# A decoder layer in float32: the last turns of both attentions' pipelines written out without units past the last

**Profile.** How to read it: one execution, slowest core, us unless ns; L and a number is a source line. 1 busy time by engine, 2 the same in 40 slices (tenths; PEclk the granted TensorE clock), 3 DMA queues, 4 the chain that set the end, 5 groups by cost and what they waited for, 6 DMA issues and landing times. The chain is left out here.

```text
span 1775.3 us, 42504 instructions
## 1 busy us (share of the span) xinstructions
PE 1666.2 (94%) x15058; PEld 1394.9 (79%) x15058; DVE 1347.5 (76%) x2416; ACT 1225.2 (69%) x4093; POOL 786.1 (44%) x1180
## 2 busy tenths in 40 slices
PE   3699999999999999999999999849999999999898
PEld 1378888888888888888888888737888888888686
DVE  2278888888888888888888888745776776776776
ACT  1278888878888878888878888746666666666210
POOL 0366666666666666666676666531110110110210
PEclk9899999999999999999999999968999999999899
DMA  2011111101111111011101110040000000000000
GB/s 106 31 46 45 40 34 45 45 30 45 45 45 36 39 45 45 30 45 45 45 30 45 45 45 30 31 176 39 1 0 0 0 0 0 0 0 0 9 16 24
DMA packets 16607, 61.14 MB, mean 34 GB/s; under 512 B 2104, under 2 KB 6336, under 8 KB 15552
## 3 DMA queue, kind: packets, MB, share of 16 engines
q1 hardware_dynamic: 16576, 60.75, 10.2%
HBM read 58.65 MB, written 2.10 MB: 34 GB/s over the span
## 5 line engine op out<-in xcount | busy, mean ns | idle before, releaser
L510 PE MATMUL bank<-x_high,w_high 128*128 (+1 forms) x532 | 228.0, 429 | 11.3 <-issue 5.8
L510 PE MATMUL bank<-x_high,w_low 128*128 (+1 forms) x532 | 209.7, 394 | 0.0
L510 PE MATMUL bank<-x_low,w_high 128*128 (+1 forms) x532 | 209.6, 394 | 0.0
L809 DVE SCALAR_TENSOR_TENSOR w_chan<-bank,head_weights,w_chan 128x504 f32<-128x504 f32 (+2 forms) x198 | 144.2, 728 | 42.3 <-ACT w_chan L683 42.2
L421 POOL TENSOR_TENSOR w_low<-head_weights,w_high 128x1024 fp32r<-128x1024 f32 x67 | 160.8, 2400 | 5.4
L809 DVE SCALAR_TENSOR_TENSOR v_chan<-bank,head_weights,v_chan 128x504 f32<-128x504 f32 (+2 forms) x201 | 146.2, 728 | 17.2 <-ACT v_chan L683 14.7
L446 POOL TENSOR_TENSOR wdec<-w_chan,expDneg 128x512 f32<-128x512 f32 x66 | 85.0, 1288 | 161.8 <-ACT w_chan L735 161.8
L809 DVE SCALAR_TENSOR_TENSOR q_chan<-bank,head_weights,q_chan 128x504 f32<-128x504 f32 (+2 forms) x198 | 144.0, 728 | 2.3
L809 DVE SCALAR_TENSOR_TENSOR k_chan<-bank,head_weights,k_chan 128x504 f32<-128x504 f32 (+2 forms) x198 | 143.6, 725 | 2.1 <-ACT k_chan L683 2.1
L683 ACT ACTIVATE q_chan<-bank,head_weights 128x512 f32<-128x512 f32 x66 | 45.4, 687 | 125.5 <-PE bank L510 125.5
L510 PEld LDWEIGHTS bank<-x_high,w_high 128*128 128x128 f32 x532 | 101.3, 190 | 25.7 <-issue 6.7
(11 more groups left out here) (257 smaller groups left out, 5598.7 us busy)
## 6 DMA issues: line engine op xcount, KB each, us to landing
head_weights<-in_w_heads SPq DMA_DIRECT2D x67, 648.5 KB, 3.9
x_all<-in_x SPq DMA_DIRECT2D x1, 2048.0 KB, 8.6
Wo<-in_Wo SPq DMA_DIRECT2D x1, 2048.0 KB, 10.4
prep_raw<-in_xWq SPq DMA_DIRECT2D x2, 1024.0 KB, 7.1
prep_Wo<-in_xWo SPq DMA_DIRECT2D x2, 1024.0 KB, 9.9
experts<-in_experts SPq DMA_DIRECT2D x1, 2048.0 KB
out<-x_all SPq DMA_DIRECT2D x16, 128.0 KB, 1.7
prep_raw<-in_xWk SPq DMA_DIRECT2D x1, 1024.0 KB, 8.2
```

The source lines that it names most:

```text
L510: last = pe.matmul(bank[:], weights[par][:, cols], inputs[:, turn, kk, :], start=(kk + i == 0), stop=(kk == KH - 1 and i == 2))
L809: dve.scalar_tensor_tensor(out=d3[:, :, shift:T], in0=x3[:, :, 0:T - shift], scalar=weights[:, c:c + 1], in1=d3[:, :, shift:T], op0=ALU.mu ...
```

**Old kernel.**

| | before |
| --- | --- |
| time, median of 3 executions | 1775.43 us (1774.72 to 1776.04) |
| profiled execution, its own time | 1777.11 us |
| span of the profile | 1775.3 us |
| TensorE busy | 1666.2 us (94%) |
| VectorE busy | 1347.5 us (76%) |
| ScalarE busy | 1225.2 us (69%) |
| GpSimd busy | 786.1 us (44%) |
| first attention, start of the additions of its 4 groups, first and last | 367.4 and 1146.2 us |
| gap from the flag to the block behind the first attention | 1148.0 to 1156.9 us |
| second attention, start of the additions of its 16 pairs, first and last | 1245.8 and 1645.0 us |

**Reference program.**

```python
def short_conv(x, w):                      # 4 taps along the tokens, then silu
    ...
q = short_conv(h @ Wq, cq); k = short_conv(h @ Wk, ck)
v = short_conv(h @ Wv, cv); w = l2norm(short_conv(h @ Ww, cw))
g = log_sigmoid(h @ Wf1 @ Wf2); beta = sigmoid(h @ Wb)
def step(carry, xs):
    Sk = Sk * exp(g_t) + k_t * (b_t * w_t)
    Sv = Sv * exp(g_t) + (b_t * w_t) * v_t
    a = softmax(q_t . Sk * SCALE)
    o_t = a . Sv
...
o = o * rsqrt(mean(o * o) + EPS) * norm_w * sigmoid(h @ Wg1 @ Wg2 + bg2)
x = x + o @ Wo
...
q = rmsnorm(h @ Wq, gq); k = rmsnorm(ctx @ Wk, gk); v = ctx @ Wv
x = x + softmax(q . k * scale) . v @ Wo
...
gates = softmax over the top 2 of (h @ gate_w.T)
x = x + sum over experts of gates * (h @ expert_w + expert_b)
```

**Change tried.** The loops end earlier, and the last turns are written out with an argument `left`, the number of units that are still to come in the turn: steps of a unit past the last are left out on every engine. In the first attention the last group has a loop of its own for its first 12 turns, and its last 4 turns are written out; GpSimd's splitting of inputs at the start of the last group is left out, the loads of weights past the last unit too, and the copy of `f1` becomes a multiplication by ones in that loop. In the second attention the last 8 turns are written out. Waits on steps that no longer happen are cut to the last unit. ScalarE's steps in both attentions and the rest of VectorE's, not shown, are guarded in the same way.

```diff
         def done(n):

-            return n + 1 + PRIMED
+            return (min(n, UNITS - 1) if isinstance(n, int) else n) + 1 + PRIMED

         def run_units(body, eng, group_start=None, group_end=None):

             body(-3, None, 1, live=1)
             body(-2, None, 0, live=2)
             body(-1, None, 1, live=3)
-            with eng.Fori(0, GROUPS) as g:
+            with eng.Fori(0, GROUPS - 1) as g:
                 if group_start is not None:
                     group_start(g)
                 with eng.Fori(0, H // 2) as j:
@@ -333,6 +333,17 @@
                         body(g * H + j * 2 + par, j * 2 + par, par)
                 if group_end is not None:
                     group_end(g)
+            with eng.Fori(GROUPS - 1, GROUPS) as g:
+                if group_start is not None:
+                    group_start(g, last=True)
+                with eng.Fori(0, H // 2 - 2) as j:
+                    for par in range(2):
+                        body(g * H + j * 2 + par, j * 2 + par, par, left=LIVE + 1)
+            g = GROUPS - 1
+            for h in range(H - 4, H):
+                body(g * H + h, h, h % 2, left=min(LIVE, H - h))
+            if group_end is not None:
+                group_end(g)

         def pairs(t):
             return t[:].rearrange("p (q c) -> p q c", q=NP)
...
-            with sp.Fori(0, UNITS // 2) as m:
+            with sp.Fori(0, UNITS // 2 - 1) as m:
...
                     load(n + 2, (n + 2) % H, par)
-            sp.wait_ge(S["gate_x"], done(UNITS))
-            sp.wait_ge(S["gx"], done(UNITS))
-            sp.wait_ge(S["hbias_s"], done(UNITS))
-            sp.wait_ge(S["convq3"], done(UNITS))
-            sp.wait_ge(S["convk3"], done(UNITS))
-            sp.wait_ge(S["convv3"], done(UNITS))
-            sp.wait_ge(S["convw3"], done(UNITS))
-            sp.wait_ge(S["w_low_s"], done(UNITS))
-            load(UNITS + 2, 2, 0)
...
-            def split_Wo_low(n, par):
+            def split_Wo_low(n, par, alone=False):
+                if alone:
+                    pool.wait_ge(S["Wo_high_s"], done(n))
                 pool.tensor_tensor(Wo_low[:], Wo[:, bass.ts(n % H, HID)], Wo_high[:], ALU.subtract).then_inc(S["Wo_low_s"], 1)
...
-            def keep_f1(n, par):
+            def keep_f1(n, par, last=False):
                 pool.wait_ge(consts_set, 8)
                 pool.wait_ge(S["gx"], done(n - 1))
-                pool.tensor_copy(f1[:], f1T[:, bass.ts(n // H, G)]).then_inc(S["f1_s"], 1)
+                cols = bass.ts(n // H, G)
+                if last:
+                    by_seq = "p (s t) -> p s t"
+                    pool.tensor_tensor(f1[:].rearrange(by_seq, s=NS), f1T[:, cols].rearrange(by_seq, s=NS),
+                                       ones[:].unsqueeze(1).broadcast_to([P, NS, T]), ALU.mult).then_inc(S["f1_s"], 1)
+                else:
+                    pool.tensor_copy(f1[:], f1T[:, cols]).then_inc(S["f1_s"], 1)
...
-            def group_start(g):
+            def group_start(g, last=False):
+                if last:
+                    return

                 pool.wait_ge(consts_set, 8)
                 pool.wait_ge(S["xq"], done(g * H - 1))
                 split_inputs(g + 1, (g + 1) % 2)

-            def body(b, h, par, live=LIVE):
+            def body(b, h, par, live=LIVE, left=LIVE):
                 other = 1 - par
-                if live > 2:
+                if live > 2 and left > 1:
                     sum_extremes(b + 1, other)
                 if live > 3:
                     sum_y(b, par)
-                weights_there(b + 3, other)
+                if left > 3:
+                    weights_there(b + 3, other)
                 if live > 3:
                     split_Wo_high(b, par)
-                split_weights(b + 3, other)
+                if left > 3:
+                    split_weights(b + 3, other)
                 if live > 3:
-                    split_Wo_low(b, par)
-                if live > 1:
+                    split_Wo_low(b, par, left < LIVE)
+                if live > 1 and left > 2:
                     halve_bias(b + 2, par)
                 if live > 3:
                     o_high_part(b, par)
                     o_low_part(b, par)
-                keep_f1(b + 3, other)
-                if live > 1:
+                if left > 3:
+                    keep_f1(b + 3, other, left > LIVE)
+                if live > 1 and left > 2:
                     decay_w(b + 2, par)
                     square_w(b + 2, par)
-                if live > 2:
+                if live > 2 and left > 1:
                     square_Z(b + 1, other)
-                if live > 1:
+                if live > 1 and left > 2:
                     coefficients(b + 2, par)

             split_inputs(0, 0)
...
+            def body(b, h, par, live=LIVE, left=LIVE):
                 other = 1 - par
-                if live > 2:
+                if live > 2 and left > 1:
                     turn_wdec(b + 1, other)
                     turn_v(b + 1, other)
-                if live > 1:
+                if live > 1 and left > 2:
                     project_k(b + 2, par)
-                if live > 2:
+                if live > 2 and left > 1:
                     score_product(b + 1, other)
-                if live > 1:
+                if live > 1 and left > 2:
                     project_q(b + 2, par)
-                if live > 2:
+                if live > 2 and left > 1:
                     turn_score(b + 1, other)
                 if live > 3:
                     turn_o(b, par)
-                if live > 1:
+                if live > 1 and left > 2:
                     gate_product(b + 2, par)
                     decays_chan(b + 2, par)
-                project_v(b + 3, other)
-                if live > 2:
+                if left > 3:
+                    project_v(b + 3, other)
+                if live > 2 and left > 1:
                     turn_probs(b + 1, other)
                 if live > 3:
                     project_out(b, par)
-                project_w(b + 3, other)
-                if live > 2:
+                if left > 3:
+                    project_w(b + 3, other)
+                if live > 2 and left > 1:
                     probs_wdec(b + 1, other)
-                decay_logits(b + 3, other)
-                if live > 1:
+                if left > 3:
+                    decay_logits(b + 3, other)
+                if live > 1 and left > 2:
                     key_query(b + 2, par)
                     sum_w(b + 2, par)
-                if live > 2:
+                if live > 2 and left > 1:
                     outputs(b + 1, other)

             run_units(body, pe, group_start=group_start)
             pe.wait_ge(far_s, 3)
-            pe.wait_ge(S["gate_s"], done(UNITS + 1))
-            pe.wait_ge(S["o_tok_s"], done(UNITS + -1))
-            pe.wait_ge(S["ssq_s"], done(UNITS + -1))
+            pe.wait_ge(S["gate_s"], done(UNITS - 1))
+            pe.wait_ge(S["o_tok_s"], done(UNITS - 1))
+            pe.wait_ge(S["ssq_s"], done(UNITS - 1))
             pe.transpose(bank3[0:1, 0:P], far_any[:], ident).then_inc(far_turned, 1)
...
-            def body(b, h, par, live=LIVE):
+            def body(b, h, par, live=LIVE, left=LIVE):
                 other = 1 - par
-                if live > 1:
+                if live > 1 and left > 2:
                     conv_w1(b + 2, par)
-                if live > 2:
+                if live > 2 and left > 1:
                     keep_wdec(b + 1, other)
-                if live > 1:
...
             run_units(body, dve, group_end=group_end)
...
         def done(n):

-            return n + 1 + PRIMED
+            return (min(n, UNITS - 1) if isinstance(n, int) else n) + 1 + PRIMED
...
             body(-1, -1, live=3)
-            with eng.Fori(0, UNITS // (2 * QUADS)) as m:
+            with eng.Fori(0, UNITS // (2 * QUADS) - 1) as m:
                 for u in range(2 * QUADS):
                     body(m * (2 * QUADS) + u, u)
+            for u in range(2 * QUADS):
+                b = UNITS - 2 * QUADS + u
+                body(b, u, left=min(LIVE, UNITS - b))
...
-            def body(b, u, live=LIVE):
+            def body(b, u, live=LIVE, left=LIVE):
                 ahead = u + 3
-                if ahead % QUADS == 0:
+                if ahead % QUADS == 0 and (not isinstance(b, int) or (b + 3) // QUADS + 1 < PAIRS):
                     pair, buf = (b + 3) // QUADS + 1, (ahead // QUADS + 1) % 2
                     pool.wait_ge(S["q_x"], done(b + 3 - 1))
                     split_pair(pair, buf)
                 if (u + 1) % QUADS == 0:
                     pair, buf = (b + 1) // QUADS + 1, ((u + 1) // QUADS + 1) % 2
                     pool.wait_ge(S["pc_early_x"], done(b))
-                    keep_ctx(pair, buf)
+                    if not isinstance(b, int) or (b + 1) // QUADS + 1 < PAIRS:
+                        keep_ctx(pair, buf)
```

(104 more changed lines are left out.)

**Estimate beforehand.** It took unused units' work to delay both attentions' ends, the first's turns being bound by TensorE. Gains of 15.4 + 8.3 = 23.7 us, less 0.7 for the clock, gave 1752.4 us, range 1748 to 1758.

**Effect.** New time over old: 0.9908, so faster.

| | before | after |
| --- | --- | --- |
| time, median of 4 executions | 1775.45 us (1774.72 to 1776.04) | 1759.24 us (1757.56 to 1760.40) |
| ratio | | 0.9908 (0.9891 to 0.9925) |
| span of the profile | 1775.3 us | 1756.4 us |

The kernel became 16.2 us faster, some 7 us less than the 23 us of the forecast. The two profiled executions lie 18.9 us apart, since the one of before was among the longer ones of its kernel and the one of after among the shorter.

A forecast was written before the change was run, and what follows sets the result against it.

The forecast's parts named there:

- turn before the last: First attention: keeps one softmax chain and one projection, about 12.3 of its 16.04 us, and gives 3.7 us.
- split of inputs at the last group's start: First attention: GpSimd no longer splits inputs past the last group; of ScalarE's 3.51 us idle, about 2.1 come back.
- third turn from the end: First attention: this turn is held by VectorE and gives only 1.6 us.
- last output product to the addition: First attention's end: 16.3 us pass where one unit's chain needs near 8, so about 8 us are gained.
- second attention's last turns: Second attention's end: 5.2 us at the last unit's projection and some 3.1 in the two turns before, 8.3 us.
- taken back by the clock: Thinned turns: matmuls at a lower granted clock take back 0.7 us of the gain.
- what bounded each place: Ends of both attentions: units that nothing uses are still computed and delay the last additions; removing them gives 23.7 us.
- The chain of one unit: First attention's end: squares and norm 2.3, scaling, transpose and gating 2.0, split 1.9, projection 1.5, near 8 us.
- the last unit's projection: Second attention's end: it started behind six projections and transposes for units past the last; freeing it gives 5.2 us.
- the two turns ahead of it: Second attention: they shed some 3.1 us, since the last unit's softmax chain no longer queues behind dropped work.
- the rival: Written-out turns: three entries into new code each stall 9 us, adding 27 us, time 1779 us; slower given 0.02.

**Why the gain was 16 us and not 23.**

The main cause: the forecast charged 0.7 us for matmuls at a lower clock, and the clock cost 4.5 us in the first attention alone. In the traced execution of the changed kernel TensorE's granted clock fell from 1.00 to 0.50 (from 2.4 to 1.2 GHz) at 1117 us, in the turn before the last, which had lost most of its matmuls, and stayed low for the 18.5 us to the group's addition. With 49 matmuls of zeros added in TensorE's idle places of that attention's last three turns the clock stayed at 1.00, the addition came 4.3 us earlier (1131.3 instead of 1135.7), and the kernel took 1754.4 instead of 1759.2 us.

Point by point, each term with the time that it gave in the traced executions. "Clock kept" is the changed kernel with these added matmuls.

| term | forecast | measured | clock kept |
| --- | --- | --- | --- |
| split of inputs at the last group's start | 2.1 | 1.7 (turn 18.80 to 17.09) | 1.7 |
| third turn from the end | 1.6 | 1.4 | 1.4 |
| turn before the last | 3.7 (12.3 left) | 1.9 (14.18 left) | 3.7 (12.32 left) |
| last output product to the addition | 8 | 4.6 (16.30 to 11.71) | 7.2 (16.30 to 9.08) |
| second attention's last turns | 8.3 | 7.2 (last pair 26.51 to 19.32) | 5.7 or 7.2 |
| taken back by the clock | -0.7 | in the rows above | |
| sum | 23.0 | 16.8 | 19.7 to 21.2 |

The second attention gave 5.7 us in the trace with the matmuls added at the first attention's end alone, where the clock fell in its last turns, and 7.2 us with matmuls added there as well. The whole kernel's medians differ by 16.2 us for the change and by 21.4 us with the clock kept. Both hold 1.6 us that no term of the forecast stands for: in the steady part of the second attention every second pair took 0.22 us more in the trace of before than in those of the other two. That part is luck. The traces' 16.8 and this 1.6 make 18.4 of the 18.9 us between the two profiled executions.

- Right: what bounded each place. Both attentions ended behind work for units that do not exist, and removing it moved the ends forward. The chain of one unit, summed from durations at full clock, was right within 0.8 us where the clock was kept: 12.3 forecast and 12.32 measured for one turn, 8.3 forecast (16.3 - 8) and 9.08 measured for the last stretch. The list of that stretch began with the squares and left out the output product's own time, 1.16 us from its start at 1122.24 to the squares at 1123.40; from there to the addition it was 7.92 us.
- Wrong: the step "of which I take back 0.7 for matmuls at a lower granted clock". At 0.50 the output product took 2.05 instead of 1.16 us, each set of four transposes 1.11 instead of 0.60 to 0.66, and the twelve matmuls of a projection stood 0.21 us apart instead of 0.12, twice. All these lie on the chain, since nothing else is left for TensorE to do: 1.9 us in the turn before the last (14.18 against 12.32) and 2.6 us behind it (11.71 against 9.08), 4.5 us against a forecast of 0.7 for both attentions. The size differs between executions: with the first attention's ends alone, at the same code, the clock was back at 1.00 for some 6 us in between, and the same two stretches took 13.57 and 10.33 us, 2.5 us above those at full clock.
- Mis-sized by 0.4 to 1.1 us each: the split (a wait for the group's addition and the squares remained), the last stretch, and the second attention. There the last unit's projection gave 5.1 us as forecast (5.2; from its low part to the addition 7.29 us before and 2.20 after), but the two turns ahead of it gave 2.1 instead of 3.1, as one chain still runs over ScalarE, VectorE and TensorE (TensorE idle 2.33 us before the last unit's shares were turned).
- Right, against the rival that code which each engine runs once would stall it and add up to 27 us: it did not. With the loops written out in the same form and all steps kept the kernel took 1776.9 us beside 1775.8, ratio 1.0004 (0.9994 to 1.0013).
- The two parts add up: the first attention's ends alone gave 10.9 us (the 1.6 us of luck among them), the second's alone 5.5, together 16.4 beside 16.2 for the change. Why the second's part was 5.5 us in the median and not the 7.2 us of its trace is not shown. A clock that falls in its last turns in some executions would fit: one trace of another kernel with the same ends had 20.78 us for the last pair, with the clock at 0.65 in part of it, but the trace kept of this one had 19.32 us and is its shortest execution. With added matmuls there, the median went from 1770.3 to 1769.3 us and the spread from 5.3 to 2.4 us, with overlapping intervals; in the kernel with both ends they gained nothing (1755.3 beside 1754.4 us).

The two levels of the clock agree with the Trainium skill's page "TensorE: Matmul & The Clock Gate", Part 1, whose table has an idle state at 1.2 GHz and a busy one at 2.4 GHz: the rows here show 0.50 and 1.00. On the written-out code, the Trainium skill's page "Runtime: NRT & Kernel Launch", section Instruction fetch mechanics, says that an engine streams a long program by itself and that the cost of going on to the next block of instructions is mostly hidden. The kernel with the same written-out code and all steps kept agrees, at a ratio of 1.0004.

Open: why every second pair of the second attention took 0.22 us more in four traces (before, the code's form alone, the second attention's ends alone without and with added matmuls) and not in the four where the first attention's steps were left out. It is worth 1.6 us, and no run tested its cause. The delay shows at the first turn of each pass of the loop. Why the clock fell in the second attention's last turns in one execution and not in another, and stayed low for 18.5 us at the first attention's end in one and for less in another, at the same work, is open too.

**What to carry to other kernels.**

Work past the end of a pipeline is worth removing when the last result waits behind it in an engine's order; sum the bare chain of the last unit from the durations in the rows, and compare it with a full turn. But that work was also what kept TensorE's clock up: once a stretch is left with a chain over several engines, sum its matmuls at the durations of the lower clock, and look at the granted clock in short stretches before trusting the full-speed ones. If the clock does fall, matmuls of zeros in the gaps that the chain leaves can give it back, as they gave back 4.8 of 7 missing us here. Where the clock fell only in some executions, at the second attention's end, the same remedy showed no gain in the whole kernel's time. Price such a fall as a range: 2.5 and 4.5 us were read from two traces of the same code.

**What the runs showed of the hardware.**

- The granted clock fell after gaps that were all short: TensorE had stood idle 0.67, 0.81 and then 1.89 us, with other work between, when it went from 1.00 to 0.50. In another execution of the same code (the first attention's ends alone) it was still at 1.00 after gaps of the same lengths and fell about 1.2 us later, counted from the output product of that turn (an estimate from the mean clocks of the stretches of 1 us).
- Once low it stayed low in that execution, while TensorE worked in bursts: 0.50 in every stretch from 1117 to the addition at 1135.7, with 6.09 of the last 11.8 us busy. In the other it was 1.00 again from 1123 to 1129 us and 0.50 from 1130 on.
- Matmuls of zeros held the clock up (1.00 in every stretch from 1112 to 1131.4 us), and cost the chain little where they ended before its next operand was ready: with 18 of them in the turn before the last, it took 12.32 us, where 12.3 had been summed for the bare chain.
- The clock's rise at the start of the second attention differs between executions by up to 1.3 us of time (6.1 to 7.4 us between the first two normalisations of k in the eight traces). It may be part of the 1 to 5 us by which executions of one kernel differ; no run shows how large a part.
